# Slot products of a graph network: 96 of 64 slots a chunk, in two halves of the array's columns, in place of 58 of 128

## What was changed

Slots are held in strips of 64 in place of tiles of 128. Each column's list of reachable slots is made from strips (3 of its homes and 5 shared, for every column), and `to_slot` has 8 x 64 = 512 columns for each of them, of which 480 are compared, for every column of edges (before: 480, 512, 544, 544, 480 and 480). One half chunk then has 48 products of 64 slots, where it had 29 of 128. The products for the upper 64 slots of a group of 128 go to partitions 0 to 63 of the PSUM bank, those for the lower to 64 to 127, and they are issued in turn. What is stored, and the summing stage, stay as they are.

```diff
+STRIP = P // 2
+STRIPS = 2 * NODE_PAIRS
+SHARED_STRIP = HOME_AT[MINI] // STRIP
...
-    home = [t for t in range(HOME_AT[k] // P, (HOME_AT[k + 1] - 1) // P + 1) if t < SHARED_TILE]
-    together = list(range(SHARED_TILE, NODE_PAIRS))
-    own, others = HOME_AT[k] - P * home[0], HOME_AT[MINI] - P * SHARED_TILE
...
+    home = [t for t in range(HOME_AT[k] // STRIP, (HOME_AT[k + 1] - 1) // STRIP + 1) if t < SHARED_STRIP]
+    together = list(range(SHARED_STRIP, STRIPS))
+    own, others = HOME_AT[k] - STRIP * home[0], HOME_AT[MINI] - STRIP * SHARED_STRIP
...
-TILE_COLUMNS = [[(k, tiles.index(t)) for k, tiles in enumerate(COLUMN_TILES) if t in tiles] for t in range(NODE_PAIRS)]
+STRIP_COLUMNS = [[(k, strips.index(t)) for k, strips in enumerate(COLUMN_STRIPS) if t in strips] for t in range(STRIPS)]
...
-                    columns = TILE_COLUMNS[g]
-                    for k, t in columns:
-                        last = e.matmul(round_bank(b, r)[:, o:o + SLOT_W], to_slot[m][:, COLUMN_FROM[k] + t * P:COLUMN_FROM[k] + (t + 1) * P],
-                                        parts[b][:, SHARE_FROM + MINI * m + k, 1:], start=((k, t) == columns[0]),
-                                        stop=((k, t) == columns[-1]))
+                    upper, lower = STRIP_COLUMNS[2 * g], STRIP_COLUMNS[2 * g + 1]
+                    for n in range(max(len(upper), len(lower))):
+                        for h, columns in enumerate((upper, lower)):
+                            if n < len(columns):
+                                k, t = columns[n]
+                                at = COLUMN_FROM[k] + t * STRIP
+                                last = e.matmul(round_bank(b, r)[STRIP * h:STRIP * (h + 1), o:o + SLOT_W], to_slot[m][:, at:at + STRIP],
+                                                parts[b][:, SHARE_FROM + MINI * m + k, 1:], start=(n == 0), stop=(n == len(columns) - 1))
```

More of the change, by code:

```diff
@@ L82 @@
 HOME_AT = [SLOT_GROUPS * sum(HOMES[:k]) for k in range(MINI + 1)]
-SHARED_TILE = HOME_AT[MINI] // P
-COLUMN_TILES, HOME_FIRST, SHARED_FIRST, USED_FROM, USED = [], [], [], [], []
+STRIP = P // 2
+STRIPS = 2 * NODE_PAIRS
+SHARED_STRIP = HOME_AT[MINI] // STRIP
+COLUMN_STRIPS, HOME_FIRST, SHARED_FIRST, USED_FROM, USED = [], [], [], [], []
 for k in range(MINI):
-    home = [t for t in range(HOME_AT[k] // P, (HOME_AT[k + 1] - 1) // P + 1) if t < SHARED_TILE]
-    together = list(range(SHARED_TILE, NODE_PAIRS))
-    own, others = HOME_AT[k] - P * home[0], HOME_AT[MINI] - P * SHARED_TILE
[L89 to L92, removed]
+    home = [t for t in range(HOME_AT[k] // STRIP, (HOME_AT[k + 1] - 1) // STRIP + 1) if t < SHARED_STRIP]
+    together = list(range(SHARED_STRIP, STRIPS))
+    own, others = HOME_AT[k] - STRIP * home[0], HOME_AT[MINI] - STRIP * SHARED_STRIP
+    homes_ahead = (STRIP * len(home + together) - own, home + together, own, own, STRIP * len(home) + others)
+    shared_ahead = (STRIP * len(together) + own + HOMES[k] * SLOT_GROUPS - others, together + home, others, STRIP * len(together) + own,
+                    others)
+    fits = own + HOMES[k] * SLOT_GROUPS <= STRIP * len(home)
+    width, strips, start, own_at, shared_at = min(homes_ahead, shared_ahead) if fits else homes_ahead
+    COLUMN_STRIPS.append(strips)
     USED_FROM.append(start)
@@ L96 @@
     SHARED_FIRST.append(shared_at - start)
-COLUMN_SLOTS = [P * len(tiles) for tiles in COLUMN_TILES]
+COLUMN_SLOTS = [STRIP * len(strips) for strips in COLUMN_STRIPS]
 COLUMN_FROM = [sum(COLUMN_SLOTS[:k]) for k in range(MINI + 1)]
 WIDEST = max(USED)
-TILE_COLUMNS = [[(k, tiles.index(t)) for k, tiles in enumerate(COLUMN_TILES) if t in tiles] for t in range(NODE_PAIRS)]
+STRIP_COLUMNS = [[(k, strips.index(t)) for k, strips in enumerate(COLUMN_STRIPS) if t in strips] for t in range(STRIPS)]
 HOT_ROW = 106
```

## The computation

```python
# x (6250, 64), src and dst (200000,), dst sorted, edge_attr (200000, 64), all float32 / int32
in_agg = segment_sum(edge_attr, src, num_segments=6250)
out_agg = segment_sum(edge_attr, dst, num_segments=6250)
h = relu(concatenate([in_agg, out_agg, x], axis=1) @ W1 + b1)      # W1 (192, 256)
out = layernorm(x + h @ W2 + b2)                                   # W2 (256, 64)
```

## Baseline

| | |
|---|---|
| time, median of 3 runs | 1360.21 us (1357.53 to 1366.92) |
| profiled execution | 1359.24 us, span 1357.4 us, granted clock 0.952 |
| TensorE, products | 1131.5 us busy, 83%, 22073 instructions |
| TensorE, weight loads | 940.0 us busy, 69% |
| VectorE | 1156.1 us busy, 85% |
| ScalarE | 1041.9 us busy, 77% |
| GpSimd | 1033.5 us busy, 76% |
| DMA | mean 185 GB/s |
| chain that ended last | PE 33%, DMA 23%, issue 19%, POOL 14% |

### Its profile

One profiled execution on the slowest core, in us unless ns is written; L12 is line 12 of the kernel. 1 busy time (PEld: TensorE's weight loads), 2 busy tenths in 40 slices (PEclk: granted clock), 3 DMA queues, 4 the chain that ended last, 5 costly groups with the idle time before them and its releaser, 6 DMA issues.

```text
span 1357.4 us, 61382 instructions
## 1 busy us (share of the span) xinstructions
PE 1131.5 (83%) x22073; PEld 940.0 (69%) x22073; DVE 1156.1 (85%) x3450; ACT 1041.9 (77%) x2337; POOL 1033.5 (76%) x639
## 2 busy tenths in 40 slices
PE   2666678888888888888888887989899989999896
PEld 2546477777777777777777776777777777777742
DVE  6766788998988898998988988988899889988786
ACT  6233577888878787887878887999989989899642
POOL 3878888788888887887877877888888877877333
PEclk9975798999999999998999998999999999999998
DMA  9432399999999999999999999999989888888541
GB/s 298 52 41 17 53 183 189 209 201 193 208 189 199 190 211 189 201 214 192 225 207 220 225 219 208 224 216 214 219 203 230 216 204 220 204 202 190 138 132 44
DMA packets 254738, 250.74 MB, mean 185 GB/s; under 512 B 103635, under 2 KB 214068, under 8 KB 254390
## 3 DMA queue, kind: packets, MB, share of 16 engines
q1 hardware_dynamic: 165512, 220.14, 57.3%
q0 software_dynamic: 88928, 27.99, 26.4%
q10 hardware_dynamic: 144, 0.48, 0.1%
HBM read 141.10 MB, written 107.41 MB: 183 GB/s over the span
## 4 chain that ended last, share of the span: by engine, by line
PE 33%; DMA 23%; issue 19%; POOL 14%; ACT 6%; DVE 4%; POOLq 1%; SPq 1%; DVEq 0%; ACTq 0%
DMA out_tables<-payload,target 21%; PE psum L1715 21%; POOL out_tables L781 13%; PE psum L1902 2%; ACT apart L943 1%; PE psum L1691 1%; ACT to_node L951 1%; PE psum L1667 1%; PE psum L1857 1%; PE psum L1914 1%; PE psum L1674 1%; ACT again_sign L894 1%; DMA feat<-in_edge_attr 1%; PE psum L1769 1%; PE psum L1737 1%
## 5 line engine op out<-in xcount | busy, mean ns | idle before, releaser
L781 POOL DMA_INDIRECT out_tables<-payload,target x604 | 1000.1, 1656 | 250.3 <-issue 159.4
L1691 PE MATMUL psum<-parts,to_slot 128*128 128x194 bf16 x4640 | 473.3, 252 | 108.0 <-ACT slots_out L876 94.3
L1691 PEld LDWEIGHTS psum<-parts,to_slot 128*128 128x128 bf16 x4640 | 390.6, 99 | 157.2 <-ACT slots_out L876 112.6
L876 ACT ACTIVATE slots_out<-psum 128x388 bf16<-128x388 f32 x800 | 350.9, 500 | 77.7 <-PE psum L1691 64.9
L1715 PE MATMUL psum<-to_node,slots_in 64*64 64x313 bf16 x9600 | 349.7, 295 | 23.8 <-issue 20.1
L1715 PEld LDWEIGHTS psum<-to_node,slots_in 64*64 64x64 bf16 x9600 | 288.2, 106 | 73.3 <-issue 35.9
L1302 DVE TENSOR_SCALAR to_slot<-iota_h,slot 128x480 bf16<-128x480 f16 (+1 forms) x960 | 301.9, 369 | 42.0 <-PE psum L1691 40.9
L1341 DVE TENSOR_SCALAR to_node<-iota_h,slot_rel 128x318 bf16<-128x318 f16 x800 | 237.7, 322 | 11.1 <-PE psum L1715 10.0
L943 ACT ACTIVATE apart<-iota_h,slot_rel 128x318 bf16<-128x318 f16 x400 | 202.7, 551 | 0.1
L951 ACT ACTIVATE to_node<-apart 128x318 bf16<-128x318 bf16 x400 | 167.0, 459 | 5.0 <-PE psum L1715 2.9
L1256 DVE TENSOR_TENSOR rest<-feat,parts 128x1024 f32<-128x1024 f32 x98 | 119.2, 1216 | 27.8 <-ACT parts L855 26.3
(11 more groups left out here) (138 smaller groups left out, 890.3 us busy)
## 6 DMA issues: line engine op xcount, KB each, us to landing
slots_in<-slot_tiles SPq DMA_DIRECT2D x376, 194.0 KB
slot_tiles<-slots_out SPq DMA_DIRECT2D x160, 388.0 KB
feat<-in_edge_attr SPq DMA_DIRECT2D x195, 256.0 KB
slot_tiles<-slots_out SPq DMA_DIRECT2D x80, 194.0 KB
out_tables<-payload,target POOLq DMA_INDIRECT x604
out_tables<-zeros POOLq DMA_DIRECT2D x4, 1600.0 KB
feat<-out_tables SPq DMA_DIRECT2D x48, 128.0 KB, 2.3
slots_in<-slot_tiles SPq DMA_DIRECT2D x48, 97.0 KB
```

The source lines that it names most:

```text
L781: e.indirect_dma_start(out_tab, at, payload[b][:, t, :], None, element_offset=k * TABLE_ROWS * D, compute_op=ALU.add).then_inc(s_tab[k], 16)
L876: e.activation(slots_out[b][:, g:g + n, m, :], round_bank(b, r)[:, 0:n * SLOT_W].rearrange("p (g w) -> p g w", w=SLOT_W), ACT.Copy).then_i ...
L1691: last = e.matmul(round_bank(b, r)[:, o:o + SLOT_W], to_slot[m][:, COLUMN_FROM[k] + t * P:COLUMN_FROM[k] + (t + 1) * P], parts[b][:, SHARE ...
```

## Forecast, written ahead of the run

The prediction took GpSimd's indirect adds to set the sharing stage's pace; most of the 13.4 us of target waits saved and nothing from the adds' own time gave about 9 us less: 1351 us, range 1328 to 1367.

## Measured

Slower: a run takes 0.73% more time than it did.

The changed kernel took 1370.83 us (median of 33 runs, 1359.99 to 1384.17) against 1360.22 us for the kernel before (33 runs, 1349.25 to 1372.06): ratio 1.0073, 95% interval 1.0055 to 1.0091. It is slower, by about 10 us, where 9 us less was forecast, and the time lies above the stated range.

The account below looks back on a forecast made before the run.

Parts of the forecast that it names:

- GpSimd's four indirect adds a chunk set the pace: Sharing stage, 200 to 830 us: 301 adds, 508.4 us busy with 122.2 us idle, fill the whole 630 us.
- 58 products become 48 pairs, 1 us a chunk less on TensorE: Sharing stage: if halves overlap, 48 pairs at about 102 ns take 4.9 us a chunk, where 58 took 5.9 us.
- Narrower comparisons are worth nothing: Comparisons of 544 and 512 elements shrink to 480; 366 ns against 373 ns was said to gain nothing.
- GpSimd's waits for its targets shrink by most of 13.4 us: Sharing stage: faster products shorten recoveries after TensorE idles, saving most of the 13.4 us, about 9 us in all.
- Nothing of the adds' own time: Sharing stage: the duration of GpSimd's indirect adds was counted as giving no saving.
- The way to the other side: TensorE in the sharing stage makes the kernel slower; chance 0.12 for slower by over 1%.
- halves that do not overlap (about 1580 us): Sharing stage: 96 products at 102 ns, 9.8 us a chunk plus 1.4 us other work, against a period of 8.4 us.
- a clock that drops more often (near 1375 us): Milder form of the slower side: more idle TensorE drops its granted clock more often, ending near 1375 us.

## Review

### Why the prediction was wrong

The main cause of the measured slowdown: with the slot products taking less time on TensorE, more of GpSimd's indirect adds start while VectorE is in an fp32 subtraction (two a chunk, which split the features into bf16 parts) and are held up by it, and the sharing stage (80 chunks, from 160 to about 840 us) consists of those adds. The direction is shown by the kernel before with 4 of its 58 products a chunk left out, nothing else changed: it is 1.95% slower (ratio 1.0195, interval 1.0160 to 1.0229), with a mean add of 1759 ns for 1689. In the changed kernel the mean between 200 and 830 us is 1749 ns. Over all 320 adds of the stage it is 1739 ns for 1685, which makes 17 us; less 3 us of shorter gaps, this is what the stage lost in its trace. Another 8 us, of the 21 us between the two traces, lie in the summing stage behind it and are not explained; the medians show 10 us in all.

- GpSimd's four indirect adds a chunk set the pace: right. In all traces the stage lasts 320 times the mean add and gap, within 1.5%, from 654 us (1680 + 362 ns, subtractions replaced by comparisons) to 743 us (1922 + 408 ns, changed kernel with subtractions in pieces).

- 58 products become 48 pairs, 1 us a chunk less on TensorE: this was miscounted. The products do overlap in pairs: in the changed kernel's trace the second of a pair mostly starts 0 to 8 ns after the first (in some rounds about 30 ns), and pairs follow each other by some 85 ns. The page "TensorEngine Tiling (Array Packing)" of the Trainium skill, section "Key Properties", says that tiles can execute loads and products in parallel, and the trace agrees. But most products are of slots that all six columns of a half chunk share, where 12 products of 128 simply become 12 pairs of 64 (0.94 us from first to last start before, 0.97 us after), and in one group only the lower strip is shared, so that five of its products stand alone. One half chunk has 28 steps in place of 29, not 24. Busy time a chunk fell from 445.6 / 4379 x 58 = 5.90 us to 407.8 / 7014 x 96 = 5.58 us: 0.3 us, not 1 us.

- Narrower comparisons are worth nothing: right, one of 480 takes 366 ns, where those of 480 to 544 took 362 to 373 ns.

- GpSimd's waits for its targets shrink by most of 13.4 us: right in direction, 13.4 to 5.5 us in the stretch from 200 to 830 us, and 8 us is close to the 9 us that the forecast was made of.

- Nothing of the adds' own time: this is the step that failed. It took the add as a constant. Its mean was 1689 ns where the median, close to the shortest, was 1553 ns. That is 41 us of excess in the stretch from 200 to 830 us, and it depends on what VectorE is doing when an add starts. It rose to 58 us. Nearly all of the rise lies in the adds that start while VectorE subtracts (34 us before, 52 us after). An add that starts in the first 0.4 us of a subtraction takes 2.3 to 3.6 us; there were 25 of these before and 40 after. With four products a chunk left out of the kernel before there were 39, and with four useless pairs a chunk added to the changed kernel 31. One that starts up to 1.0 us ahead of a subtraction is not held (97 and 77 adds, 1554 and 1552 ns).

- The way to the other side, halves that do not overlap (about 1580 us) or a clock that drops more often (near 1375 us): the halves do overlap. Between 190 and 835 us TensorE had 51 us at the 1.2 GHz level before and 61 us after. A late TensorE would reach the end directly only through GpSimd's gaps, which did not grow (406 and 396 ns). The long adds do not lie in these stretches either: in the changed kernel the 31 adds that start at the lower level took 1637 ns, the others 1763 ns. Whether the drops shift the later meetings of VectorE and GpSimd was not tested. The time at the lower level went the same way as the kernel's: 79 us with products left out, 44 us with useless ones added to the changed kernel.

Why less work on TensorE brings more collisions is shown only in part. The other engines run further ahead of GpSimd and are then stopped by it more: ScalarE's wait for GpSimd, before it may overwrite what an add reads, was 29.1 us before, 41.5 us in the changed kernel and 47.7 us with products left out. It was 23.7 us with four useless pairs of products a chunk added to the changed kernel, where the time came back to 1.0032 of before and the mean add to 1714 ns. The mean time from VectorE's targets to the first add of their chunk went from 2.4 us to 3.3 us with the change, to 2.8 us with products left out and to 2.5 us with pairs added. Neither measure ranks all four kernels as their mean adds do, and each kernel has one trace. That these longer runs ahead and stops are what moves the subtractions onto the starts of the adds is argued from this, not isolated. A run with VectorE's order changed so that its subtractions could not meet an add was not tried, and the replacement of the subtractions by comparisons, in both kernels (0.9946 and 0.9978 of before), did not settle it, as those comparisons held adds too. With the subtractions done in four pieces both kernels were 5 to 6% slower, and the changed one was the faster by 0.8%; that speaks against a fixed cost of the new products.

### What to carry to other kernels

Where a GpSimd-issued DMA sets the pace, take the spread of its duration as a cost of its own: a mean of 1689 ns where the shortest adds take 1551 ns says that something holds it, and anything that shifts another engine's timing can move that term, even work taken off an engine that has slack. Look first at what VectorE does when the long ones start. And count overlapped products by the steps that are left once the pairs are made, group by group, not by halving their number.

### What the runs showed that was not expected

- An engine with slack can be too fast: 7% of the slot products left out cost 1.95%, and about 0.25 us a chunk of useless products took the changed kernel from 1.0073 to 1.0032 of before.
- An indirect add that starts 0.1 us into a 1.21 us fp32 subtraction on VectorE takes 3.05 us in place of 1.55 us. The extra 1.50 us is longer than the subtraction itself. An add that starts ahead of the subtraction takes its 1.55 us.
- Cutting such a subtraction in four pieces did not let the add in: mean add 1917 ns, and 6.3% more time.
